# A graph network kernel: the first block of gathered rows is taken from x and multiplied by the relations after its sum

## The chip, the core and the metric

The kernel runs on one core of one Trainium2 chip. The metric is the device time of one execution in microseconds. The kernel before takes 1623.4 us, the median of three executions (1620.92 to 1623.53).

## What is computed

Four graph layers over 3125 nodes with 64 features and 103125 edges, sorted by their destination; each layer adds its result to its input and normalizes every node:

```python
msg = sum over r of (x[src] * (etypes == r)) @ weight[r]     # 16 relations
x = _layernorm(x + segment_sum(msg, dst))                     # layer 0
x = _layernorm(x + concat(mean of x[src] by dst, x) @ W.T + b)   # layer 1
x = _layernorm(x + segment_sum(x[src] * edge_weight, dst))    # layer 2
x = _layernorm(x + L3(x))     # four more such sums, |differences|, a product with fc_w, PReLU
```

Only layer 0 needs the type of an edge. The sums of the later layers are products with a matrix of edge weights or of edge counts (3125 by 3125), which the kernel builds once.

## The kernel before, in words

**Head.** Everything that layer 0 can need is made first: `y_unit` (L1228) multiplies all nodes by all 16 relations on TensorE, ScalarE and VectorE copy the products out (L656, L814), and SyncE stores them in DRAM as `rel_rows`, 50,000 rows of 64 (L476). Beside it the edges' numbers are transposed to the partitions (L1246) and a few tables are worked out on VectorE: for each tile of 128 edges its first and last destination (L1254), for each frame where it goes. At the end of the head VectorE works out one flag (L892 to L915): whether the edges fall in the windows that the fast way counts on. If they do not, every engine takes a slower way.

**Two kinds of frames.** A frame is 4 tiles of 128 edges; there are 202. A **matrix frame** builds the weight and the count matrix: VectorE compares (L953, L957), ScalarE scales and copies (L699, L703), TensorE multiplies the one-hot tiles (L1330, 12 instructions a frame: 4 products in float32 of two each, 4 in bfloat16), VectorE adds the first node and copies (L932, L933), ScalarE copies the rest (L692, L693), and SyncE stores one chunk of the matrices in DRAM after the other (L487). A **row frame** makes layer 0's sum: GpSimd gathers for each of its 4 tiles 128 rows of `rel_rows` with one indirect DMA (L604), VectorE compares (L965, 4 instructions), TensorE adds the rows up by destination (L1340, 4 products of two instructions). Seven row frames are a **block** (28 tiles); there are 29 blocks, the last one of 6 frames. After each block its sum is turned to its place in `acc` (L939 to L948, L1314).

**Room.** `gathered` holds two blocks. The gather of frame k of block b waits until TensorE has used frame k of block b - 2 (`rel_done`); the very first gather waits until the last store of `rel_rows` has landed (L597).

**Order.** The order is written out by hand and is the same on all engines. A hardware loop of 12 turns (`LOOPS`) holds 16 matrix frames in two halves of `SF` = 8; the matrix frames 1 to 7 of a half bring one row frame each, frame 0 none. So 192 matrix frames and 168 row frames pass in the loop; behind it 10 matrix frames bring the 7 row frames of block 24 (`AHEAD`). Then VectorE normalizes the first 20 of 25 node columns (L1094 to L1105), SyncE waits for the last store of the matrices (L499) and lets the others into the room that the building used (`stage_free`, L510). From there TensorE runs the 27 row frames of the blocks 25 to 28 (`MID` = 25 and on) mixed with 36 slices of the product for layer 1 (L1421); SyncE loads the slices (L527). GpSimd waits for the flag ahead of the gathers of block `MID`.

**The rest** (layers 1 to 3, L1454 and L1465 above all) needs all of layer 0 and is not touched by the change.

Of the kernel before, what the change touches and what calls it, by code (L numbers as in the profile page):

```python
# [11 lines left out]
P = 128  # L12
# [45 lines left out]
assert len(AHEAD) == NF - SUMS and sum(AHEAD) == KF and ROWS == KF * (MID - 1)  # L58

# [38 lines left out]
def build(nc, x_in, src_in, dst_in, type_in, weight_in, rel_w, l1_w, l1_b, fc_w, fc_b, prelu_a, out):  # L98
    with ExitStack() as ctx:
# [66 lines left out]
        xt = body.take([P, PAIRS, P])  # L166
        assert body.at <= stage_end
        body.at = stage_end
# [29 lines left out]
        t_w = body.take([1, 3 * G])  # L198
        t_l = body.take([1, 3 * G])
# [16 lines left out]
        count_f = body.take([P, TILES])  # L216
        build_end = body.at
# [15 lines left out]
        y_t = sb("y_t", [P, COLS + P - PC])  # L233

# [34 lines left out]
        pads_set = sem("pads_set")  # L269
        src_loaded = sem("src_loaded")  # L270
# [283 lines left out]
        def _(pool):  # L554
# [23 lines left out]
            pool.memset(acc[:, 0:CH, F:D1], 0.0).then_inc(acc_made, 1)  # L578
            pool.dma_start(l1_rows[:, 0, :], l1_w[:, 0:F]).then_inc(w_loaded, 16)
# [27 lines left out]
            for b in range(MID):  # L607
                gather(b)
# [28 lines left out]
        def _(act):  # L637
# [35 lines left out]

            def stage_sums(i, half):
                act.copy(e_stage[:, half, :, :], e_all[:, bass.ds(ST * i, ST), 0:3]).then_inc(staged, 1)
# [6 lines left out]
            stage_rows(0, 0)  # L682
            act.sem_inc(evicted, 1)

# [21 lines left out]
            with act.Fori(0, LOOPS) as it:  # L706
                for j in range(2 * SF):
# [4 lines left out]
                    if j % SF == 5:  # L712
                        act.wait_ge(dsel_ready, KF * (2 * it + j // SF) + 2)
                        act.sem_inc(act_passed, 1)
                        stage_rows(2 * it + j // SF + 1, 1 - j // SF)
                    put_out(f - 1, 1 - j % 2, q, q2)
            for j in range(NF - SUMS):
                f = SUMS + j
                q, q2 = frame_sums(f, f % 2, j // SF, G * (j % SF))
                if j == 3:  # L720
                    at = ST * (2 * LOOPS + 1)
                    act.copy(e_stage[:, 1, 0:G * NF - at, :], e_all[:, at:G * NF, 0:3]).then_inc(staged, 1)
# [56 lines left out]
        def _(v):  # L779
# [14 lines left out]

            v.wait_ge(src_loaded, 48)
# [9 lines left out]
            link(v.tensor_copy(dst_f[:, :, :], dst_i[:, :, :]))  # L805
            v.wait_ge(gid_made, 1)
# [29 lines left out]

            base = dmin[:, 0:NB * NT].rearrange("p (f g) -> p f g", g=G)[:, :, 0:1]
# [48 lines left out]
            v.tensor_copy(small[:, :], ps[:, 4, 128:128 + 2 * F + 1]).then_inc(small_copied, 1)  # L886


            tiles_min, tiles_max = dmin[0:1, 0:NF * G], dmax[0:1, 0:NF * G]
            bases = tiles_min.rearrange("o (f g) -> o f g", g=G)[:, :, 0:1].to_broadcast([1, NF, G])  # L890
            for k, bound in enumerate((tiles_min, tiles_max)):
                v.tensor_tensor(t_v[:, k, :].rearrange("o (f g) -> o f g", g=G), bound.rearrange("o (f g) -> o f g", g=G), bases, ALU.subtract).then_inc(spread_step, 1)  # L892
            v.tensor_tensor(t_g[:, 0:NF - 1], dmin[0:1, G:G * NF:G], dmin[0:1, 0:G * (NF - 1):G], ALU.subtract)
            v.tensor_scalar(t_g[:, NF - 1:NF], dmin[0:1, G * (NF - 1):G * (NF - 1) + 1], -1.0, float(N - 1), ALU.mult, ALU.add).then_inc(spread_step, 1)
            v.tensor_tensor(t_p[:, 0:NB - 1], dmin[0:1, NT:NB * NT:NT], dmin[0:1, 0:(NB - 1) * NT:NT], ALU.subtract)
            v.tensor_scalar(t_p[:, NB - 1:NB], dmin[0:1, (NB - 1) * NT:(NB - 1) * NT + 1], -1.0, float(N - 1), ALU.mult, ALU.add).then_inc(spread_step, 1)
            for s, (a, b) in enumerate(SUB):
                v.memset(t_l[:, s:s + 1], -float(a))
                v.memset(t_l[:, G + s:G + s + 1], float(b - 1))
# [649 lines left out]
```

## Time and profile before

| | |
|---|---|
| median of three runs | 1623.4 us |
| the profiled execution | 1624.14 us, of which the trace spans 1622.4 us |
| TensorE / VectorE / ScalarE / GpSimd busy | 1267.0 / 856.9 / 786.7 / 800.0 us |
| first gather starts, last gather starts | 57.9 us, 1090.0 us |
| first and last matrix frame on TensorE | 70.2 us, 967.4 us |
| last row frame of layer 0 ends on TensorE | 1105.3 us |

All times inside the trace count from its start. The stages overlap: the gathers begin at the end of the head, and the row frames of the last four blocks run beside the first product of layer 1.

### The profile page before, as it was taken

The page shows a single profiled execution, that of the slowest core. Times are in us where ns is not written, and L with a number is a line of the kernel's source. Part 1 is how long each engine was busy: PE and PEld are TensorE (multiplying, and loading weights), DVE is VectorE, ACT ScalarE, POOL GpSimd, SP SyncE. Part 2 cuts the span into 40 slices and gives each one's busy share as a digit, 9 for nine tenths or more (in the row PEclk, how much of TensorE's full clock was granted, in tenths as well). Part 3 has the DMA queues.
Part 4 walks back from the last instruction along what each step waited for, and adds up shares of the span by engine and source line. Part 5 has one row for each costly group of instructions (what it writes and reads, how often), then busy time and mean ns, then how long its engine had stood idle before and what let it go on. Part 6 is the DMA issues. An engine that isn't in the chain of part 4 may idle for free.

```text
span 1622.4 us, 27166 instructions
## 1 busy us (share of the span) xinstructions
PE 1267.0 (78%) x7594; PEld 914.9 (56%) x7595; DVE 856.9 (53%) x3124; ACT 786.7 (48%) x1595; POOL 800.0 (49%) x842
## 2 busy tenths in 40 slices
PE   6587776777777777777677774998697999999994
PEld 3376665666666666666566663555344555555564
DVE  4787778878687787868687772222202000000033
ACT  4487777878687787878687871000001000000001
POOL 2477777777777777777777777760000000000000
PEclk9799999999899998989898895899798999999996
DMA  9348767678697877877896769898997787878740
GB/s 284 132 68 127 121 97 116 105 118 122 106 132 115 119 106 106 124 112 115 115 136 102 114 106 200 326 395 322 420 372 276 296 324 307 328 304 326 305 158 20
DMA packets 235679, 307.36 MB, mean 189 GB/s; under 512 B 189184, under 2 KB 192532, under 8 KB 235524
## 3 DMA queue, kind: packets, MB, share of 16 engines
q1 hardware_dynamic: 206444, 278.38, 66.1%
q0 software_dynamic: 26176, 26.63, 9.6%
q10 hardware_dynamic: 2904, 0.94, 0.4%
q14 instruction: 137, 1.12, 0.3%
q8 instruction: 18, 0.29, 0.1%
HBM read 211.95 MB, written 93.91 MB: 189 GB/s over the span
## 4 chain that ended last, share of the span: by engine, by line
PE 39%; POOL 18%; DMA 14%; issue 10%; DVE 9%; ACT 4%; SPq 2%; DVEq 1%; ACTq 1%; POOLq 0%
POOL body L604 18%; PE ps L1454 18%; PE ps L1330 7%; DMA body<-rel_rows,body 7%; DMA body<-weights_t 5%; PE ps L1421 5%; PE ps L1340 3%; ACT body L699 2%; DVE body L957 2%; PE ps L1465 2%; DVE body L953 2%; SPq L487 2%; DVE body L965 1%; PE ps L1521 1%; PE ps L1228 1%
## 5 line engine op out<-in xcount | busy, mean ns | idle before, releaser
L604 POOL DMA_INDIRECT body<-rel_rows,body x806 | 787.8, 977 | 245.9 <-issue 239.8
L1330 PE MATMUL ps<-body 128*128 128x175 f32 (+5 forms) x2418 | 493.3, 359 | 188.3 <-ACT body L699 170.9
L1330 PEld LDWEIGHTS ps<-body 128*128 128x128 f32 (+1 forms) x2418 | 382.6, 174 | 267.1 <-issue 215.7
L699 ACT ACTIVATE body<-body 128x175 f32<-128x175 bf16 (+3 forms) x808 | 327.6, 477 | 143.0 <-DVE body L957 134.1
L1454 PE MATMUL ps<-body 128*64 128x375 f32 (+1 forms) x2250 | 365.3, 463 | 33.9 <-DVE body L1105 23.5
L1454 PEld LDWEIGHTS ps<-body 128*64 128x64 f32 x2250 | 180.4, 136 | 215.3 <-issue 143.4
L1340 PE MATMUL ps<-body 128*128 128x65 f32 x1612 | 224.7, 286 | 58.2 <-DMA body<-rel_rows,body 54.9
L1340 PEld LDWEIGHTS ps<-body 128*128 128x128 f32 x1612 | 212.6, 205 | 84.5 <-issue 70.9
L957 DVE TENSOR_SCALAR body<-body 128x175 bf16<-128x175 f32 (+3 forms) x808 | 238.3, 355 | 0.7 <-issue 0.5
L692 ACT COPY body<-ps 128x950 f32 x203 | 197.4, 972 | 65.1 <-DVE body L933 64.7
L965 DVE TENSOR_SCALAR body<-body 128x128 f32<-128x128 f32 x806 | 180.1, 300 | 82.5 <-PE ps L1340 80.7
L730 ACT COPY y_t<-ps 128x375 f32<-128x375 f32 (+1 forms) x45 | 20.2, 449 | 368.9 <-PE ps L1454 368.9
L953 DVE TENSOR_SCALAR body<-body 128x128 f32<-128x128 f32 x808 | 181.2, 302 | 25.3 <-issue 21.9
L1187 DVE COPY body<-ps 128x1024 f32<-128x1024 f32 x4 | 4.9, 1224 | 310.3 <-PE ps L1454 310.3
L932 DVE TENSOR_TENSOR body<-body,ps 128x50 f32 x203 | 49.9, 246 | 156.6 <-PE ps L1330 152.0
L933 DVE COPY body<-ps 128x475 f32 x203 | 131.8, 649 | 0.1
L703 ACT CAST body<-body 128x512 bf16<-128x512 f32 x202 | 121.8, 603 | 0.0
L693 ACT COPY body<-ps 128x475 f32 x203 | 113.8, 561 | 0.0
L1421 PE MATMUL ps<-body 128*64 128x375 f32 (+1 forms) x450 | 84.9, 485 | 0.2 <-issue 0.2
L1421 PEld LDWEIGHTS ps<-body 128*64 128x64 f32 x450 | 35.0, 141 | 36.0 <-issue 29.9
L757 ACT COPY y_t<-ps 128x375 f32<-128x375 f32 (+1 forms) x9 | 4.0, 449 | 94.9 <-PE ps L1421 94.9
L1170 DVE TENSOR_TENSOR x<-ps,body 128x1600 f32<-128x1600 f32 x1 | 1.8, 1823 | 84.5 <-PE ps L1465 84.5
(183 smaller groups left out, 478.2 us busy)
## 6 DMA issues: line engine op xcount, KB each, us to landing
body<-weights_t SPq DMA_DIRECT2D x140, 937.5 KB, 8.0
weights_t<-body SPq DMA_DIRECT2D x120, 312.5 KB
counts_t<-body SPq DMA_DIRECT2D x120, 312.5 KB
body<-counts_t SPq DMA_DIRECT2D x40, 937.5 KB, 8.9
body<-rel_rows,body POOLq DMA_INDIRECT x806, 6.2
rel_rows<-body SPq DMA_DIRECT2D x12, 1024.0 KB, 5.9
body<-weights_t_last SPq DMA_DIRECT2D x25, 312.5 KB, 5.5
weights_t_last<-body SPq DMA_DIRECT2D x5, 312.5 KB
```

The lines of the kernel that those rows point to most:

```text
L604: pool.indirect_dma_start(out=gathered[:, b % 2, G * k + s, 0:F], out_offset=None, in_=y_dram[:, :], in_offset=bass.IndirectOffsetOnAxis(a ...
L692: act.copy(stage[:, :, :, bass.ds(q + 1, FW - 1)], frame)
L699: last = act.activation(key_w[:, b, KO[s]:KO[s] + KW[s]], key_b[:, b, KO[s]:KO[s] + KW[s]], ACT.Copy, scale=e_stage[:, half, s0 + s, 2:3])
L703: act.copy(sel_b[:, b, :, :], sel_f[:, b, :, :]).then_inc(sel_ready, 1)
L933: v.tensor_copy(stage[:, 1, :, bass.ds(q2 + 1, FW - 1)], ps[:, 2 * b + 1, 0:FC].rearrange("p (d c) -> p c d", c=CH)[:, :, 1:FW]).then_inc( ...
L953: last = v.tensor_scalar(sel_f[:, b, s, :], iota_f[:, 0:P], e_stage[:, half, s0 + s, 0:1], None, ALU.is_equal)
L957: last = v.tensor_scalar(key_b[:, b, KO[s]:KO[s] + KW[s]], iota_f[:, CH * SUB[s][0]:CH * SUB[s][1]], e_stage[:, half, s0 + s, 1:2], None, ...
L965: last = v.tensor_scalar(dsel[:, b, s, :], iota_f[:, 0:P], to(s), None, ALU.is_equal)
L1330: last = pe.matmul(ps[:, 2 * b + m, CH * SUB[s][0]:CH * SUB[s][1]], sel[:, b, s, :], key[:, b, KO[s]:KO[s] + KW[s]], start=(s == 0), stop= ...
L1340: last = pe.matmul(ps[:, 6 + half, 0:D1], dsel[:, b, s, :], gathered[:, half, G * k + s, :], start=(k == 0 and s == 0), stop=(last_one and ...
L1421: last = pe.matmul(o, x1[:, c, :], m[:, :, ci, :], start=(c < ends[0] + 2), stop=(c >= ends[1] - 2))
L1454: last = pe.matmul(o, x[:, c, :], m[:, 0:blocks, ci, :], start=(c < 2), stop=(c >= CH - 2))
```

## The change

**Block 0.** Its 28 tiles no longer gather from `rel_rows` but from `x` (28 indirect DMAs on GpSimd, near the start of the program, ahead of the 12 loads of the small weights that GpSimd issues too). The list of source nodes is loaded first on SyncE, converted on VectorE, transposed on TensorE and copied back as integers. Later, ahead of the first matrix frame, VectorE makes for each tile a one-hot comparison of 20 nodes by 16 relations (`z_sel`, 320 columns; fewer for the first three tiles, 496 for the last), and TensorE sums the tile's rows into 128 nodes by 16 relations over 65 rows (64 features and a one), that is, four banks. The four banks are copied out by ScalarE and VectorE, and 16 products with the relations (`rel_one`) give the block's sum.

**Order.** `SF` goes from 8 to 9, `LOOPS` from 12 to 11: a turn holds 18 matrix frames and 14 row frames (the frames 0 and 8 of each half bring none). In the loop run the blocks 1 to 22. Behind it 4 matrix frames bring the 7 row frames of block 23. `MID` goes from 25 to 24, so 34 row frames are left for the stage beside layer 1's product (27 before). GpSimd gathers 23 blocks ahead of its wait for the flag, block 24 and on behind it.

**Flag.** The instructions that work out the flag move on VectorE from ahead of the loop to behind it, ahead of the 4 last matrix frames; four instructions join them (do block 0's tiles fall in their windows?).

```diff
-SF = 8
+SF = 9
-LOOPS = 12
-ROWS = 2 * KF * LOOPS
-AHEAD = [0, 1, 1, 0, 1, 1, 0, 1, 1, 1]
-MID = NB - 4
+LOOPS = 11
+ROWS = 2 * KF * LOOPS + KF
+AHEAD = [2, 2, 2, 1]
+MID = NB - 5
+ZS, ZB, ZW = 4, 11, 20
+Z_NODES = [(max(ZS * t - ZB, 0), ZS * t - ZB + ZW if t < NT - 1 else P) for t in range(NT)]
+ZN = 512 // RELS
...
 # SyncE, first instruction
+            sp.dma_start(z_src[:, :], src_in[0:NT * P].rearrange("(t p) -> t p", p=P)).then_inc(z_src_loaded, 16)
 # GpSimd, ahead of the loads of the small weights
+            pool.wait_ge(z_idx_made, 1)
+            for t in range(NT):
+                pool.indirect_dma_start(out=z_rows[:, t, 0:F], out_offset=None, in_=x_in[:, :],
+                                        in_offset=bass.IndirectOffsetOnAxis(ap=z_idx[:, t:t + 1], axis=0)).then_inc(rows_landed[0][t // G], 16)
...
-            for b in range(MID):
+            for b in range(1, MID):
                 gather(b)
             pool.wait_ge(flag_ready, 1)
...
 # ScalarE
+            act.copy(rel_one[0:F, :, 0:F], rel_sb[0:F, :, :]).then_inc(z_one_step, 1)
...
+            act.wait_ge(z_summed, 1)
+            act.copy(z_sums[0:D1, 0:2 * ZN, :].rearrange(FLAT), ps[0:D1, 0:2, :].rearrange(FLAT)).then_inc(z_copied, 1)
 # VectorE: head
+            v.tensor_copy(z_src_f[:, :], z_src[:, :]).then_inc(z_step, 1)
+            v.wait_ge(z_put, 1)
+            v.tensor_copy(z_idx[:, :], ps[:, 7, 0:NT]).then_inc(z_idx_made, 1)
...
+            v.scalar_tensor_tensor(out=z_key_f[:, :], in0=dst_f[0:NT, 0, :], scalar=float(RELS), in1=scr_f[0:NT, 0, :], op0=ALU.mult, op1=ALU.add).then_inc(z_step, 1)
+            v.memset(rel_one[0:D1, :, :], 0.0).then_inc(z_one_step, 1)
 # VectorE: ahead of the loop, where the flag was worked out
+            v.tensor_copy(z_key[:, :], ps[:, 4, 384:384 + NT]).then_inc(z_key_made, 1)
+            for t, (a, b) in enumerate(Z_NODES):
+                if t >= 2:
+                    v.wait_ge(z_used, t - 1)
+                v.tensor_scalar(z_sel[:, t % 2, 0:RELS * (b - a)], iota_f[:, 0:RELS * (b - a)], float(RELS * a), z_key[:, t:t + 1], ALU.add, ALU.is_equal).then_inc(z_sel_ready, 1)
+            v.wait_ge(z_summed, 1)
+            v.tensor_copy(z_sums[0:D1, 2 * ZN:P, :].rearrange(FLAT), ps[0:D1, 2:4, :].rearrange(FLAT)).then_inc(z_copied, 1)
+            v.wait_ge(z_through, 1)
...
 # TensorE, ahead of the loop
+            for t, (a, b) in enumerate(Z_NODES):
+                pe.wait_ge(z_sel_ready, t + 1)
+                if t % G == 0:
+                    pe.wait_ge(rows_landed[0][t // G], 16 * G)
+                for bank in range(a // ZN, -(-b // ZN)):
+                    c, d = max(a, ZN * bank), min(b, ZN * bank + ZN)
+                    last = pe.matmul(ps[0:D1, bank, RELS * (c - ZN * bank):RELS * (d - ZN * bank)], z_rows[:, t, :],
+                                     z_sel[:, t % 2, RELS * (c - a):RELS * (d - a)], start=bank not in banks, stop=(t == NT - 1), skip_group_check=True)
+                last.then_inc(z_used, 1)
...
+            pe.wait_ge(z_copied, 2)
+            for r in range(RELS):
+                last = pe.matmul(ps[:, 6, 0:D1], z_sums[0:D1, :, r], rel_one[0:D1, r, :], start=(r == 0), stop=(r == RELS - 1))
+            last.then_inc(z_through, 1)
```

## Rows read from the trace of the kernel before

**Rows 1.** Page, groups of instructions: busy us, mean ns, idle before and its cause.

```profile
L604 POOL DMA_INDIRECT body<-rel_rows,body x806 | 787.8, 977 | 245.9 <-issue 239.8
...
L1340 PE MATMUL ps<-body 128*128 128x65 f32 x1612 | 224.7, 286 | 58.2 <-DMA body<-rel_rows,body 54.9
```

**Rows 2.** Waits of GpSimd: us in total, times, longest.

```profile
POOL body L597 <- DMA rel_rows<-body: 43.8, 1, 43.8
```

**Rows 3.** Instructions of line 604 alone: ns of one, first and last start.

```profile
L604 POOL DMA_INDIRECT body<-rel_rows,body x806: 940/944/1913, 57.9 to 1090.0; - x162
...
DMA to landing us min/median/max: 2.3/6.2/11.5
```

**Rows 4.** Timeline of TensorE, sixth turn of the loop: start, us, idle before.

```profile
424.39 2.21 PE L1330 MATMUL ps<-body 128*128 128x175 f32 x12 [1.63 <-ACT body L699]
...
430.46 6.97 PE L1330 MATMUL ps<-body 128*128 128x175 f32 x24 [3.02 <-ACT body L699]
...
440.31 2.21 PE L1330 MATMUL ps<-body 128*128 128x175 f32 x12 [2.04 <-ACT body L699]
...
464.21 2.20 PE L1330 MATMUL ps<-body 128*128 128x175 f32 x12 [0.65 <-ACT body L699]
467.57 2.21 PE L1330 MATMUL ps<-body 128*128 128x175 f32 x12 [1.15 <-DVE body L933]
...
471.95 2.20 PE L1330 MATMUL ps<-body 128*128 128x175 f32 x12 [1.33 <-ACT body L699]
```

**Rows 5.** The same timeline around a shorter seam, and where the thirteenth turn would begin.

```profile
711.94 3.52 PE L1330 MATMUL ps<-body 128*128 128x175 f32 x12 [1.76 <-ACT body L699]
...
725.95 3.86 PE L1330 MATMUL ps<-body 128*128 128x175 f32 x12 [1.65 <-ACT body L699]
...
930.71 5.83 PE L1330 MATMUL ps<-body 128*128 128x175 f32 x24
```

**Rows 6.** Timeline of all engines, end of the head.

```profile
56.07 0.79 PE L1297 MATMUL ps<-body 1*128 1x129 f32 x2
...
57.89 1.95 DVE L892 TENSOR_TENSOR body<-body 1x808 f32<-1x808 f32 x2
...
64.84 0.14 DVE L915 TENSOR_SCALAR tab_flag<-body 1x1 int32<-1x1 f32 x1
...
65.98 1.01 DVE L953 TENSOR_SCALAR body<-body 128x128 f32<-128x128 f32 x4 [0.66 <-DVE body L918]
...
70.18 6.22 PE L1330 MATMUL ps<-body 128*128 128x175 f32 x24 [12.43 <-ACT body L699]
```

**Rows 7.** Timeline, nearest work to the new sums, copies and products.

```profile
28.04 1.22 DVE L814 COPY body<-ps 128x1024 f32<-128x1024 f32 x1 [2.15 <-PE ps L1228]
...
31.62 1.68 PE L1254 MATMUL ps<-body 128*128 128x420 f32 x4
```

**Rows 8.** Busy time by stretch: PE, PEld, DVE, ACT, POOL, granted clock, DMA share, GB/s.

```profile
20.00:40.00 20.00, 18.13 (x80) 7.69 (x76) 12.38 (x14) 12.82 (x15) 0.00 (x0) 1.00 1.01 403
...
70.00:74.00 4.00, 3.82 (x12) 3.10 (x13) 0.88 (x4) 3.89 (x9) 3.09 (x4) 0.50 0.11 28
74.00:78.00 4.00, 3.50 (x22) 2.85 (x20) 3.42 (x15) 1.44 (x2) 3.08 (x4) 0.96 0.15 30
...
300.00:600.00 300.00, 222.13 (x1312) 191.41 (x1311) 237.15 (x937) 234.15 (x486) 228.96 (x234) 0.93 0.80 118
...
1040.00:1080.00 40.00, 39.94 (x247) 22.20 (x248) 10.33 (x45) 1.89 (x4) 30.21 (x32) 1.00 1.02 395
```

**Rows 9.** Chain that ended last, end of the matrices and last row frame: start, us.

```profile
972.22 0.64 SPq L487
...
1002.00 0.02 SPq L510
...
1102.45 1.04 PE ps L1340 x8
...
1104.71 0.60 PE ps L1340 x4
```

More of the change, by code:

```diff
@@ L166, in build @@
         xt = body.take([P, PAIRS, P])
+        z_src = body.take([NT, P], I32)
+        z_src_f = body.take([NT, P])
+        z_key_f = body.take([NT, P])
         assert body.at <= stage_end
+        body.restart()
+        z_sums = body.take([P, P, RELS])
+        assert body.at <= 3 * TG * P * 4
+        body.at = 3 * TG * P * 4
+        rel_one = body.take([P, RELS, D1])
+        assert body.at <= 5 * TG * P * 4
         body.at = stage_end
@@ L197, in build @@
         t_v = body.take([1, 2, NF * G])
-        t_w = body.take([1, 3 * G])
-        t_l = body.take([1, 3 * G])
+        t_w = body.take([1, 3 * G + 2])
+        t_l = body.take([1, 3 * G + 2])
+        t_z = body.take([1, 2 * NT])
         t_x = body.take([1, 2])
@@ L216, in build @@
         count_f = body.take([P, TILES])
+        z_sel = body.take([P, 2, ZC])
+        z_idx = body.take([P, NT], I32)
+        z_key = body.take([P, NT])
         build_end = body.at
@@ new lines, in _ @@
+            for s, (a, b) in enumerate(SUB):
+                v.memset(t_l[:, s:s + 1], -float(a))
+                v.memset(t_l[:, G + s:G + s + 1], float(b - 1))
+            for k, most in enumerate((FW - 1, PC - 1, 0, 0, ZB, ZW - ZB - 1)):
+                v.memset(t_l[:, 2 * G + k:2 * G + k + 1], float(most)).then_inc(spread_step, 1)
+            v.scalar_tensor_tensor(out=t_z[:, 0:NT], in0=iota_f[0:1, 0:NT], scalar=float(ZS), in1=dmin[0:1, 0:NT], op0=ALU.mult, op1=ALU.subtract)
+            v.scalar_tensor_tensor(out=t_z[:, NT:2 * NT], in0=iota_f[0:1, 0:NT], scalar=-float(ZS), in1=dmax[0:1, 0:NT], op0=ALU.mult, op1=ALU.add).then_inc(spread_step, 1)
@@ L1255, in bounds @@
                 last.then_inc(bound_put, 1)
-            for u in range(8):
+            for u in range(2):
+                y_unit(u)
+            pe.wait_ge(z_idx_made, 1)
+            for u in range(2, 8):
                 y_unit(u)
@@ L1300, in _ @@
                 wait_y_copied(pe, u)
+            pe.wait_ge(z_ones, 1)
+            banks = set()
+            for t, (a, b) in enumerate(Z_NODES):
[6 more added lines that the diff above has]
+                                     z_sel[:, t % 2, RELS * (c - a):RELS * (d - a)], start=bank not in banks, stop=(t == NT - 1), skip_group_check=True)
+                    banks.add(bank)
+                last.then_inc(z_used, 1)
+            pe.wait_ge(z_used, NT)
+            pe.sem_inc(z_summed, 1)
+            pe.wait_ge(z_copied, 2)
+            pe.wait_ge(z_one_step, 3)
+            for r in range(RELS):
+                last = pe.matmul(ps[:, 6, 0:D1], z_sums[0:D1, :, r], rel_one[0:D1, r, :], start=(r == 0), stop=(r == RELS - 1))
+            last.then_inc(z_through, 1)
+            pe.wait_ge(z_through, 1)
+            pe.sem_inc(rel_done, KF + 2)
             def zero(bank, width):
```

127 lines of the change are left out of this document (73 added, 54 removed).

## The prediction

> **What bounds the kernel now.** I began with the costliest groups and the waits, since they say whether an engine ever waits. GpSimd's gathers do not: 806 of them, and nearly all idle time before them is its own issue, 239.8 us, 0.3 each [rows 1]. First start 57.9, last 1090.0 us [rows 3], so a gather costs (1090.0 - 57.9) / 805 = 1.282 us and a row frame of four 5.13 us. Only ahead of the first does GpSimd wait, 43.8 us for the stores of `rel_rows` [rows 2].
>
> The timeline of TensorE gives the other pace. Between two seams of the loop the matrix frames run free: 440.31 to 471.95 is 31.64 us for 8 frames with 7 row frames, and the frame without a row frame takes 467.57 - 464.21 = 3.36 us [rows 4]. At a seam all engines stand still for a moment: 424.39 to 440.31 is 15.9 us for four frames that would take about 11.8 (two at 4.0, one at 3.4, one at 4.4) [rows 4]. That seam loses 4.1 us, a short one (711.94 to 725.95) some 2.2 [rows 5]. A turn of the loop would so take 2 x 31.6 + 2.2 to 4.1 = 65.5 to 67.4 us, but takes (930.71 - 70.18) / 12 = 71.7 us [rows 5, 6]: 14 row frames at 5.13. **The gathers set the loop's pace.** Behind it (1002 to 1105 us) they don't: TensorE is busy for 39.94 of 40 us [rows 8].
>
> **The spine of the sum** is the end of the last row frame, 1104.71 + 0.60 = 1105.3 us [rows 9]. The remaining 517.1 us need all of layer 0 and stay. I look for the new value of 1105.3.
>
> **Part 1, block 0 leaves GpSimd's long stream.** 28 gathers run before the stream, in GpSimd's wait of 43.8 us: some 6 us (index list loaded, turned, copied) + 28 x 1.28 = 42 us. The 12 small loads issued behind them end at 49 us instead of 12; the products that need them start at 55, so 0 to 2 us late. The stream has 778 gathers: -28 x 1.282 = -35.9 us, if it never waits. The gathers' bytes fall beside stores that fill the DMA engines from 20 to 40 us [rows 8], so I let the stream and the head begin 1 us late (0 to 4). It begins at 59, and reaches the end of block 23 at 59 + 644 x 1.282 = 884.6 us.
>
> **Part 2, the new sums ahead of the loop.** The small products end at 56.07 + 0.79 = 56.9 [rows 6]; four copies and the first comparison bring the first new matmul to about 59. The windows hold 9 + 13 + 17 + 24 x 20 + 31 = 550 nodes, times 16 = 8800 columns. Nearest price: 2 products of 420 float32 columns in 1.68 us, 2.0 ns a column [rows 7], so 17.6 us, and 0.6 for the 15 windows that cross a bank. The granted clock was 0.50, its lower level (1.2 GHz), up to 74 us and 0.96 after it, when TensorE had begun again at 70.18 [rows 6, 8]: 4 us at half pace cost 2 more. Sums: 20.2 us. VectorE's comparisons (some 0.35 us each, in two buffers) hide beside them. Copies of two banks: 1.2 us [rows 7]. Sixteen products of 65 columns: four cost 1.04 us [rows 9], so 4.2 us. VectorE's start as before 1.0. That is 59 + 20.2 + 1.2 + 4.2 + 1.0, about 86, with the head's 1 us **87 us** for VectorE's first matrix frame, 65.98 before [rows 6]: +21. It includes the gain of the flag, which stood there from 57.89 to 64.98. Lower end 83 (no late head, full clock); upper end 102 (lower clock throughout).
>
> **Part 3, the loop.** Per half 9 frames with 7 row frames: 31.64 + 3.36 = 35.0. Two halves and a seam of 3.5: 73.5 us, against 14 x 5.13 = 71.8 of gathers. **The bound changes**: the frames are now slower than the gathers, by little. 11 turns: 808.5 us, ends at 87 + 808.5 = 895.5. With seams of 2.2 or 4.1, 881 to 902; and two frames running without row frames may cost 3.5 each, +3. Filling the room holds nothing up: the gathers lead the row frames by 25 to 45 us, the room is 14 x 5.13 = 72.
>
> **Part 4, the flag behind the loop.** Its instructions take 64.98 - 57.89 = 7.1 us [rows 6], the four more 0.7 by their like. Ready at 895.5 + 7.8 = 903.3. Queued behind on VectorE: the last 4 matrix frames. And on GpSimd the wait for the flag stands ahead of block 24: it arrives at 884.6 and **waits 19 us**, which the trace of before, with the flag at 65, doesn't show. From there 134 gathers: last start 903.8 + 133 x 1.282 = 1074.3, landed 7.2 later (issue and the median landing, 6.2 [rows 3]), last row frame 0.6: **1082.1**.
>
> **Part 5, the stage behind the matrices, by TensorE.** Frame 198 on TensorE 4.2 us behind VectorE (as 65.98 to 70.18 [rows 6]): 907.5. Three frames with two row frames, 4.0 + 0.9 each, and 4.8 from the last to the store: 927. Last store to free room 1002.0 - 972.2 = 29.8 [rows 9]: 957. Slices and row frames as before, 1105.3 - 1002.0 = 103.3, and 7 more row frames at 1.04 [rows 9] = 7.3: **1067.6**. Later than that is the gathers' 1082.1, so they end the stage, 23.2 us earlier than 1105.3.
>
> **Sum.** 1622.4 - 23.2 = 1599.2, and 1.7 outside the span = 1600.9 for the profiled execution; its 1624.1 stood 0.7 above the median, so 1600.2. I add 1 us for GpSimd's branch behind the flag: **1601 us**. Inside this case S (first frame) of 83 to 92 and a turn of 72.5 to 74.5 give 1586 to 1617.
>
> A rule is weighed here. The trace shows a loss at each seam, whatever engine was ahead [rows 4, 5]; I priced it per seam, 11 instead of 12, at 3.5 us. The Trainium skill, "Runtime: NRT & Kernel Launch", section "Instruction fetch mechanics", has the engines' instruction memory as a queue of two lines filled in order, with no cache that a loop would profit from. By that rule the price hangs on the jump, as I took it. Were it one of length, a body 9/8 as long would cost 3.9 a seam, 4.8 us more in all, 1606.
>
> **Rivals.**
> (a) *GpSimd never waits at the flag*, since the frames run as fast as the gathers (short seams, sums done early: flag at 885). Then the last gather starts at 59 + 777 x 1.282 = 1055 and lands by 1063, TensorE's 1067.6 less up to 19 lies below, and the stage ends at 1063 to 1068: 1105.3 - 37 to 42, 1582 to 1586 us. For it: the gap is only 19 us. Against: both short seams and the short head are needed. Chance 0.17.
> (b) *The frames' own pace, slower than before.* The free stretch I used is the first half of a turn; if the second half's longer frames are the engines' own and not the gathers', then the two added frames add fully: 71.7 + 2 x 3.36 = 78.4 a turn, the flag at 87 + 862.7 + 7.8 = 957.5, the stage's end at 1136.3: +31, 1654 us. It decides from a turn of 75.6 us, where the flag comes at 926.5 and the end at 1105.3 again. Against: in second halves TensorE waits for the gathered rows by name, 54.9 us in all [rows 1], and both halves have the same work. Chance 0.12, of which 0.02 lands within no change.
> (c) *The new sums or the head are dear*: clock at its lower level throughout (+15), or columns dearer: +9 to +15, 1610 to 1616, with the head's delays up to 1623. Chance 0.11.
> (d) *VectorE holds up the early gathers.* In the loop, where VectorE is busy for 237 of 300 us [rows 8], a gather's median is 944 ns, its longest 1913 [rows 3]. If each early one took the longest, 28 x (1.91 + 0.3) = 62 us from 6, the sums would begin at 68, +9 us: 1610 us. Chance 0.03. The rule behind it is in the Trainium skill, "SBUF - State Buffer", section "Who interferes with whom": one lock on the port pair that VectorE and GpSimd share, so that descriptors are not written beside some copies. By the 3.1 us that this page gives for a DMA so held up, an estimate is 28 x 3.4 = 95 us and 1643 us; the gathers in the loop, at a median of 944 ns, do not agree.
> (e) *The change doesn't do what it says*: an edge outside its window would set the flag and start the slow way, hundreds of us. In the reference's inputs block 0's tiles start at nodes 0, 3, 7, 11 ... 104, all inside; block 24 starts at node 2611, past the 2500 that are needed. Chance 0.02.
> The forecast's own case: 0.55.
>
> **How the numbers follow.** Likeliest: 1601. The range leaves out (b), (e) and the outermost of (a): 1584 to 1626. About 0.2% (3 us) is what a measurement here can tell from no change. Faster than 1620: 0.53 of the forecast's case, 0.17 of (a), 0.07 of (c), 0.03 of (d) = 0.80. Within: 0.02 + 0.02 (b) + 0.03 (c) = 0.07. Slower: 0.10 (b), 0.01 (c), 0.02 (e) = 0.13.
>
> **What would show it.** Gathers of `x` between 6 and 42 us; first matrix frame on VectorE at 87 (83 to 102); a turn of 73.5 us with hardly a wait for gathered rows in it; one wait of GpSimd for VectorE's flag of about 19 us near 885; last gather start near 1074; last row frame near 1082. Wrong I am if a turn takes over 75.6 us, if GpSimd's wait at the flag is missing, or if TensorE runs without a gap up to the last row frame.

## The result, and the profile after

| | before | after |
|---|---|---|
| median, us | 1623.45 (1620.92 to 1623.53) | 1700.45 (1698.24 to 1710.46) |
| ratio to before | 1 | 1.049, 95% interval 1.045 to 1.053 |
| span of the profiled execution, us | 1622.4 | 1698.7 |
| first matrix frame on VectorE | 65.98 | 89.44 |
| loop, us a turn | 71.7 (16 frames) | 82.6 (18 frames) |
| first work behind the last turn, VectorE | | 997.56 |
| end of the last row frame | 1105.3 | 1183.9 |

The forecast was 1601 us and faster. The kernel became slower by 4.9%. The work behind the last row frame is as it was (517.1 us before, 1698.7 - 1183.9 = 514.8 after), so the loss lies ahead of it: 1183.9 - 1105.3 = 78.6 us.

The head came nearly as forecast. The timeline of the changed kernel (start, duration, engine, line, operation; in brackets the idle time before it and its releaser):

```profile
40.45 0.95 POOL L617 DMA_INDIRECT y_t<-x,body  x1 [0.30 <-issue]
...
60.64 18.99 PE L1387 MATMUL ps<-body,y_t 128*65 128x144 f32 x86 [1.78 <-DVE body L947]
...
81.03 7.04 PEld L1396 LDWEIGHTS ps<-body 65*128 65x128 f32 x32 [2.26 <-DVE body L949]
81.03 7.23 PE L1396 MATMUL ps<-body 65*128 65x65 f32 x32 [1.41 <-DVE body L949]
...
89.44 0.76 DVE L987 TENSOR_SCALAR body<-body 128x128 f32<-128x128 f32 x3 [0.95 <-PE ps L1402]
```

The last gather of `x` ends at 41.4 us, the sums take 19 us, and only the sixteen products are dearer than I had them, 7.2 us for 4.2.

The loop did not come as forecast. From 89.44 to 997.56 are 908.1 us for 11 turns, 82.6 each, where 73.5 stood in the sum. The groups of page part 5 (busy, mean ns of one, idle before them and what ended most of it) show no operation of the loop that is slower than before, [rows 1] for GpSimd's:

```profile
L644 POOL DMA_INDIRECT body<-rel_rows,body x778 | 763.9, 982 | 354.1 <-issue 261.7
L1428 PE MATMUL ps<-body 128*128 128x175 f32 (+5 forms) x2418 | 486.8, 356 | 302.2 <-ACT body L745 287.7
...
L745 ACT ACTIVATE body<-body 128x175 f32<-128x175 bf16 (+3 forms) x808 | 327.6, 477 | 207.8 <-DVE body L991 133.9
```

The waits between 100 and 960 us (engine, line, releaser: us in total, times, longest) show what is new. Before:

```profile
POOL body L604 <- issue: 199.3, 654, 0.3
PE ps L1340 <- DMA body<-rel_rows,body: 54.9, 33, 5.4
DVE body L953 <- issue: 21.9, 10, 3.6
ACT body L699 <- issue: 8.2, 3, 2.8
```

After:

```profile
POOL body L644 <- issue: 176.5, 579, 0.3
POOL body L644 <- PE ps L1438: 91.2, 23, 18.6
ACT body L745 <- issue: 72.7, 6, 17.0
DVE body L987 <- issue: 50.4, 8, 9.8
```

TensorE's wait for gathered rows is gone, GpSimd now waits for room behind TensorE, and ScalarE and VectorE wait for "issue", that is for nothing that another engine does, up to 17.0 us at a time. (The view puts a wait down to "issue" only where no engine's work ended within 1 us of its end. So it can put part of the same stops down to the engine that finished last, and the sums of issue are a lower bound of the stops.) These long waits of issue stand at one place, where the hardware loop jumps back. The worst one:

```profile
248.68 11.52 SPq L522 DMA_DIRECT2D counts_t<-body  x5
...
259.56 0.97 DVE L987 TENSOR_SCALAR body<-body 128x128 f32<-128x128 f32 x4 [7.78 <-issue]
...
270.55 1.62 ACT L745 ACTIVATE body<-body 128x175 f32<-128x175 bf16 x4 [17.00 <-issue]
...
272.32 4.96 PE L1428 MATMUL ps<-body 128*128 128x175 f32 x18 [18.18 <-ACT body L745]
```

And a mild one, between two stores:

```profile
406.93 11.33 SPq L522 DMA_DIRECT2D counts_t<-body  x5
...
432.61 1.62 ACT L745 ACTIVATE body<-body 128x175 f32<-128x175 bf16 x4 [4.76 <-issue]
...
434.38 6.69 PE L1428 MATMUL ps<-body 128*128 128x175 f32 x24 [6.01 <-ACT body L745]
```

In the first the seam falls on a chunk store that SyncE is issuing, in the second it comes 7 us behind one.

What the engines wait for stands in the DMA queues. The queue of instructions in the 22 us of the worst seam, and in the 22 us behind it (packets, MB, share of the DMA engines' time):

```profile
q14 instruction: 5, 0.04, 0.7%
```

```profile
q14 instruction: 1, 0.01, 0.1%
```

Of the five packets of 8 KB two come before VectorE starts again at 259.56, and three more before or as ScalarE does, at 270.55. At each of the ten seams four to six such packets come between the stop and just behind ScalarE's start. The store whose issue ends at 260.2 keeps the DMA engines full for longer; they empty just as ScalarE comes back (busy PE, PEld, DVE, ACT, POOL, granted clock, DMA share, GB/s):

```profile
264.00:268.00 4.00, 0.00 (x0) 0.00 (x0) 0.10 (x1) 0.00 (x0) 2.84 (x3) 0.50 1.10 177
270.00:273.00 3.00, 0.68 (x2) 0.71 (x3) 0.00 (x0) 2.45 (x6) 2.11 (x3) 0.50 0.12 27
```

The granted clock read 0.50 there, the lower of its two levels (1.2 GHz), while TensorE stood idle; what that adds to a seam was not measured.

The ten seams cost TensorE 113.6 us in all, 11.4 on average. Where the first engine stopped (its first start behind the jump less its wait), against the issue of the nearest store, gives an order; all ten seams of after, and two of the eleven of before:

| the engine stops | store's issue | TensorE idle |
|---|---|---|
| after, 251.8 | 245 to 260 | 18.2 |
| after, 583.2 | 576 to 591 | 16.5 |
| after, 911.5 | 910 to 925 | 15.9 |
| after, 163.0 | 162 to 177 | 12.9 |
| after, 669.6 | 656 to 671 | 12.2 |
| after, 344.5 | 327 to 342 | 9.6 |
| after, 830.7 | 833 to 849 | 9.3 |
| after, 502.2 | 505 to 520 | 7.0 |
| after, 425.7 | 403 to 418 | 6.0 |
| after, 752.8 | 731 to 746 | 6.1 |
| before, 783.6 | 761 to 775 | 4.5 |
| before, 424.2 | 397 to 412 | 3.0 |

Within an issue a stop costs 12 to 18 us, 2 us ahead of one or 3 us behind its end 7 to 10, and 7 us behind it 6. The kernel before has the same order within itself: its four stops 7 to 9 us behind an issue cost TensorE 3.4 to 4.5 us, the seven at 11 to 15 us behind one 1.3 to 3.2.

A chunk's counts are complete each 8.08 frames (202 frames for 25 chunks). A turn of 16 frames is just under two chunks, so before, the seams always met the stores at nearly the same place, 7 to 15 us behind the issue of one. A turn of 18 frames is 2.23 chunks, and the seams wander over the stores.

Outside the seams the frames run as forecast. VectorE's start of the third frame of a turn (frame 2, counted from 0), of frame 11, and of frame 2 of the next turn, with a seam in the second stretch alone:

```profile
277.97 0.87 DVE L987 TENSOR_SCALAR body<-body 128x128 f32<-128x128 f32 x4
...
313.69 0.87 DVE L987 TENSOR_SCALAR body<-body 128x128 f32<-128x128 f32 x4
...
362.11 0.87 DVE L987 TENSOR_SCALAR body<-body 128x128 f32<-128x128 f32 x4
```

The first stretch, nine frames with seven row frames, takes 35.7 us here and 35.0 on average of the eleven turns (34.6 to 35.7); the second takes 48.4 here. Six frames in a second half take 24.7 us on average, six in a first half 23.8.

Behind the loop, the flag and the end of the stage:

```profile
1006.77 1.10 POOL L644 DMA_INDIRECT body<-rel_rows,body  x1 [32.91 <-issue]
...
1175.41 1.94 PE L1438 MATMUL ps<-body 128*128 128x65 f32 x8 [6.51 <-DMA body<-rel_rows,body]
...
1182.91 0.99 PE L1438 MATMUL ps<-body 128*128 128x65 f32 x4
```

GpSimd waits 32.9 us for the flag, and the gathers end the stage, as Part 4 had it, 102 us later than there.

### The profile page after: what moved, and what is told of

Same layout as the page of the kernel before. It is cut to its first block, busy times and chain, and to the rows that moved or that the text cites. A ratio compares the mean times of both kernels' runs of the same rounds, so it can differ in the third digit from the quotient of the medians.

```text
span 1698.7 us, 27278 instructions
## 1 busy us (share of the span) xinstructions
PE 1274.2 (75%) x7653; PEld 913.7 (54%) x7654; DVE 863.6 (51%) x3134; ACT 787.8 (46%) x1592; POOL 805.1 (47%) x843
## 3 DMA queue, kind: packets, MB, share of 16 engines
q14 instruction: 126, 1.03, 0.2%
## 4 chain that ended last, share of the span: by engine, by line
PE 45%; DVE 18%; issue 14%; DMA 8%; ACT 7%; DVEq 3%; SPq 3%; ACTq 2%; POOL 1%; POOLq 0%; PEldq 0%
PE ps L1552 17%; PE ps L1428 13%; ACT body L745 6%; DVE body L991 6%; DMA body<-weights_t 5%; PE ps L1519 4%; DVE body L987 4%; DVE body L999 3%; PE ps L1438 2%; SPq L522 2%; PE ps L1563 2%; DVEq L476 2%; DMA counts_t<-body 2%; PE ps L1299 1%; PE ps L1387 1%
## 5 line engine op out<-in xcount | busy, mean ns | idle before, releaser
L644 POOL DMA_INDIRECT body<-rel_rows,body x778 | 763.9, 982 | 354.1 <-issue 261.7
L1428 PE MATMUL ps<-body 128*128 128x175 f32 (+5 forms) x2418 | 486.8, 356 | 302.2 <-ACT body L745 287.7
L1428 PEld LDWEIGHTS ps<-body 128*128 128x128 f32 (+1 forms) x2418 | 377.7, 172 | 385.0 <-issue 335.1
L1552 PE MATMUL ps<-body 128*64 128x375 f32 (+1 forms) x2250 | 366.6, 464 | 33.6 <-DVE body L1174 23.5
L991 DVE TENSOR_SCALAR body<-body 128x175 bf16<-128x175 f32 (+3 forms) x808 | 234.1, 350 | 1.9 <-issue 1.5
L999 DVE TENSOR_SCALAR body<-body 128x128 f32<-128x128 f32 x778 | 173.8, 300 | 93.8 <-PE ps L1438 92.4
L1438 PE MATMUL ps<-body 128*128 128x65 f32 x1556 | 208.8, 280 | 9.7 <-DMA body<-rel_rows,body 6.5
L1438 PEld LDWEIGHTS ps<-body 128*128 128x128 f32 x1556 | 200.2, 201 | 28.7 <-issue 23.7
L987 DVE TENSOR_SCALAR body<-body 128x128 f32<-128x128 f32 x808 | 181.5, 297 | 56.8 <-issue 50.4
L773 ACT COPY y_t<-ps 128x375 f32<-128x375 f32 (+1 forms) x45 | 20.2, 449 | 369.9 <-PE ps L1552 369.9
L1519 PE MATMUL ps<-body 128*64 128x375 f32 (+1 forms) x450 | 89.4, 494 | 0.2 <-issue 0.2
L1239 DVE TENSOR_TENSOR x<-ps,body 128x1600 f32<-128x1600 f32 x1 | 1.8, 1825 | 85.5 <-PE ps L1563 85.5
```

Of the source, the lines that this page charges most:

```text
L644: pool.indirect_dma_start(out=gathered[:, b % 2, G * k + s, 0:F], out_offset=None, in_=y_dram[:, :], in_offset=bass.IndirectOffsetOnAxis(a ...
L987: last = v.tensor_scalar(sel_f[:, b, s, :], iota_f[:, 0:P], e_stage[:, half, s0 + s, 0:1], None, ALU.is_equal)
L991: last = v.tensor_scalar(key_b[:, b, KO[s]:KO[s] + KW[s]], iota_f[:, CH * SUB[s][0]:CH * SUB[s][1]], e_stage[:, half, s0 + s, 1:2], None, ...
L999: last = v.tensor_scalar(dsel[:, b, s, :], iota_f[:, 0:P], to(s), None, ALU.is_equal)
L1428: last = pe.matmul(ps[:, 2 * b + m, CH * SUB[s][0]:CH * SUB[s][1]], sel[:, b, s, :], key[:, b, KO[s]:KO[s] + KW[s]], start=(s == 0), stop= ...
L1438: last = pe.matmul(ps[:, 6 + half, 0:D1], dsel[:, b, s, :], gathered[:, half, G * k + s, :], start=(k == 0 and s == 0), stop=(last_one and ...
```

## The experiments

**Theory.** At each jump back of the loop VectorE and ScalarE have to fetch their instructions over the DMA engines, and a chunk store in flight delays that; the frame order of the change lets stores and jumps meet. **Rivals**: the fetch is dear by the body's length alone; the new block 0 or the flag's place carries the loss; the frames' own pace with nine matrix frames to a half.

In the experiments' jobs the kernel before took 1639 to 1663 us, so ratios are compared, not times. Their traces differ from the first two in one thing that bears on the theory: a chunk store is issued in 15 to 20 us, not 14 to 17. No trace of the kernel before itself was kept there.

**Stores taken out of the loop, changed kernel.** In the loop each store writes 16 of 128 partitions, and all are written once more behind it, from buffers that hold later chunks by then; the matrices are wrong. Only the loop is read; the whole takes 2275.6 us.

```diff
-def store(i, at, done):
+def store(i, at, done, rows=P):
...
-    sp.dma_start(block_view(to, i)[cg], stage[:, m, CI * cg:CI * cg + CI, at:at + BLK]).then_inc(done, 16)
+    sp.dma_start(block_view(to, i)[cg][0:rows], stage[0:rows, m, CI * cg:CI * cg + CI, at:at + BLK]).then_inc(done, 16)
...
-store(i, FW + BLK * (i % 2), blk_stored)
+store(i, FW + BLK * (i % 2), blk_stored, 16)
+for i in range(CH):
+    store(i, FW + BLK * (i % 2), blk_stored)
+    sp.wait_ge(blk_stored, STORE * (CH + i) + STORE)
```

> The changed kernel, but while the matrices are built each store of a chunk writes only 16 of its 128 partitions; all chunks are stored in full again behind the loop, so the total is longer by far and only the loop is read (the output is not the reference's). In the changed kernel a turn of 18 frames takes (997.6 - 89.4) / 11 = 82.6 us, of which some 12 are lost at its seam, and ScalarE and VectorE wait there for nothing that the profile names ('issue', 17.0 and 9.8 us at most). Theory A, the loop's jump back needs instructions that are fetched by the same DMA engines which the stores fill: the seam falls to about 4 us and a turn to 73 to 75 us. Theory B, the body is longer and its fetch costs that by itself: the turn stays at 80 us or more.

Timeline at a seam, and ScalarE's wait between 100 and 960 us:

```profile
328.34 1.62 ACT L748 ACTIVATE body<-body 128x175 f32<-128x175 bf16 x4 [4.28 <-issue]
...
330.11 4.12 PE L1431 MATMUL ps<-body 128*128 128x175 f32 x12 [5.53 <-ACT body L748]
```

```profile
ACT body L748 <- issue: 43.8, 10, 4.9
```

All ten seams are now alike, 5.2 to 6.1 us on TensorE. A turn takes (873.20 - 175.58) / 9 = 77.5 us, between what the two theories expected. So the stores are what makes seams uneven and long, 5 us a turn; but without them a turn is still 4.0 over my 73.5. The free stretch is as in the changed kernel (35.1 us), so what is left lies at the seam.

**The same in the kernel before** (2256.0 us; the same part written twice).

> The kernel before with the same small stores in the loop (output not the reference's, total longer). Control for the run above. Theory A: its seams already fall between two stores, so a turn stays at 71.7 us, set by the gathers, with seams of 2 to 4 us. Theory B: the same 71.7. A turn clearly below 71.7 would say that the stores slow the gathers too.

VectorE's waits between 100 and 960 us, and ScalarE at a seam:

```profile
DVE body L956 <- PE ps L1333: 11.9, 6, 2.2
DVE body L956 <- issue: 10.3, 5, 2.2
```

```profile
350.79 1.62 ACT L702 ACTIVATE body<-body 128x175 f32<-128x175 bf16 x4 [3.84 <-DVE body L960]
```

A turn takes (919.34 - 67.23) / 12 = 71.0 us. The engines stop at each seam here too: VectorE 22.2 us in eleven seams (24.7 in the kernel before, with its full stores), ScalarE 2.9 to 3.9 us each, for 3.9 to 4.9 with 18 frames. The view gives ScalarE's stops to VectorE, whose comparison ended last. From the first stop to ScalarE's start pass 4.6 to 4.9 us with 16 frames and 6.0 to 6.7 with 18, both without stores. So a small part, some 1.4 us a seam, hangs on the body. Which property of it (instructions, bytes, where it begins) no run separates. TensorE's idle at these seams, 0.2 to 3.4 us for 5.2 to 6.1, can't be set against it: the gathers set this kernel's pace, and a row frame stands ahead of each of its seams, where the body of 18 has none.

**The frame order alone, on the kernel before**: halves of 9 frames, old block 0, old place of the flag.

```diff
-SF = 8
+SF = 9
-LOOPS = 12
+LOOPS = 11
-AHEAD = [0, 1, 1, 0, 1, 1, 0, 1, 1, 1]
-MID = NB - 4
+AHEAD = [2, 2, 2, 1]
+MID = NB - 6
...
-                    if k >= 0:
+                    if 0 <= k < KF:
...
```

> The kernel before with the new order alone: 11 turns of 18 matrix frames and 14 row frames, 7 row frames beside the last 4 matrix frames; block 0 is still gathered from rel_rows, the flag still worked out ahead of the loop, 41 row frames (blocks 23 to 28) left for the later stage. Theory A and theory B both: a turn of about 82 us, loop ends at 66 + 908 = 974 us, stage ends 30 + 20 + 103 + 15 later, about 1146 against 1105: 1660 us or more, slower than before. If instead block 0's new sums spoil the loop (their code, their buffers), this kernel keeps turns of 74 us: loop ends at 880, gathers end at 1091 as before, about 1622 us.

1719.33 us, ratio 1.046 (1.041 to 1.050).

```profile
POOL body L604 <- PE ps L1338: 96.3, 19, 21.4
ACT body L699 <- issue: 92.7, 7, 17.5
DVE body L951 <- issue: 55.4, 8, 9.9
```

A turn takes (1008.70 - 67.76) / 11 = 85.5 us, for the 82 expected. The order alone costs what the whole change costs, with the same three waits. Neither the new block 0 nor the flag's place is needed for the loss.

**The other way round: the changed kernel with the old order of frames.**

```diff
-SF = 9
+SF = 8
-LOOPS = 11
+LOOPS = 12
-AHEAD = [2, 2, 2, 1]
-MID = NB - 5
+AHEAD = [0, 1, 1, 0, 1, 1, 0, 1, 1, 1]
+MID = NB - 3
...
```

> The changed kernel with the order of before: 12 turns of 16 matrix frames and 14 row frames; block 0 from x as in the change, so blocks 1 to 24 run in the loop, block 25 beside the last 10 matrix frames, 20 row frames are left. Theory A: the seams fall between the stores again (a chunk is finished every 8.08 frames), lose 2 to 4 us each, and the gathers set the pace of 71.7 a turn once their lead is used up. Loop and tail end with block 25's gathers, 60 + 700 x 1.282 = 957 us, last store issued near 975, the stage ends at 975 + 30 + 103 - 7 = 1101 against 1105: about 1619 us. Theory B also gives short seams, as the body is the old one. If the sums of block 0 were what slows the loop: over 1660 us.

1670.58 us, ratio 1.017 (1.012 to 1.021).

```profile
DVE body L989 <- issue: 59.1, 10, 9.6
...
ACT body L745 <- issue: 13.9, 3, 6.1
```

Two thirds of the loss are back, not all as expected. The seams are more alike again, but they lie nearer to the stores than in the kernel before. The loop's first stop, ahead of VectorE's start at 162.15, comes 4 us behind a store's issue (133 to 152), where it was 11 us behind one before: the first turn is shorter (66 us from the loop's start to the stop, 69 before), and the issue takes longer (18 us, 15 before). All eleven stops lie 1 to 10 us behind an issue, and TensorE stands for 4 to 11 us. A turn takes (903.56 - 93.86) / 11 = 73.6 us. Here, with 16 frames, a stop 6 to 7 us behind an issue costs 5.0 to 7.3 us; in the changed kernel, with 18, one 7 us behind cost 6: the place of seam and store counts far more than the body.

**Stores moved onto the seams, kernel before.** Each store but the last begins two frames later.

```diff
-                sp.wait_ge(evicted, frames)
+                sp.wait_ge(evicted, sp.snap(frames + 2) if i < CH - 1 else frames)
```

> The kernel before; SyncE begins the store of each chunk 2 frames (about 9 us) later than it could, nothing else. There the seams of the loop fall just ahead of a store and just behind the one before; now the store before is still in flight at most seams. Theory A (instruction fetch queues behind the stores): seams grow from 2 to 4 us to 6 to 10, a turn from 71.7 to 74 to 78 us, and the kernel is 1.5 to 4% slower. Theory B (length of the body): seams and turns as before, ratio within 0.5% of 1. If the turns grow and the seams don't, the room of the stage is what holds (VectorE would wait for SyncE by name).

1830.13 us, ratio 1.112 (1.108 to 1.116), far more than expected. A seam, and the waits:

```profile
399.48 8.97 SPq L487 DMA_DIRECT2D counts_t<-body  x3
...
415.96 0.88 DVE L953 TENSOR_SCALAR body<-body 128x128 f32<-128x128 f32 x4 [9.20 <-issue]
...
420.14 1.62 ACT L699 ACTIVATE body<-body 128x175 f32<-128x175 bf16 x4 [12.25 <-issue]
...
421.91 2.50 PE L1330 MATMUL ps<-body 128*128 128x175 f32 x6 [12.66 <-ACT body L699]
```

```profile
DVE body L953 <- issue: 88.4, 10, 10.0
DVE body L932 <- SPq L499: 87.7, 9, 14.4
ACT body L699 <- issue: 73.6, 6, 14.8
```

Nothing in the loop's body was touched, and every seam, its stop now in the last 5 us of an issue or 1 us behind it, costs TensorE 7 to 15 us instead of 1.3 to 4.5. The late stores also leave no room in the stage (87.7 us of waits for SyncE), so the 11% is two costs, and only the waits of issue, 162 us for 30, speak to the theory.

**The flag's work moved ahead**, changed kernel: the same 33 lines stand behind VectorE's copy of the new sums, beneath the sixteen products.

```diff
+            tiles_min, tiles_max = dmin[0:1, 0:NF * G], dmax[0:1, 0:NF * G]
...
+            v.sem_inc(flag_ready, 1)
```

> The changed kernel with the flag worked out on VectorE where it waits for the 16 products of block 0 (7.4 us), ahead of the loop. GpSimd's wait of 32.9 us in front of block 24 goes; VectorE has 7.6 us less between the loop and its last 4 frames. The last row frame stands at 1183.8 us by the gathers; by TensorE alone it would be some 8 us earlier, and that moves up by 7.6 more: 12 to 16 us gained, the ratio about 1.040 instead of 1.049. If the flag's wait were the main loss: 30 us or more gained.

1724.46 us, ratio 1.046 (1.040 to 1.053), not to be told from 1.049, nor from the 1.040 expected. GpSimd's wait for the flag is gone. Its wait for room between 100 and 960 us was 91.2 us in the changed kernel (121.6 in the repetition at the end of this section), and is:

```profile
POOL body L644 <- PE ps L1438: 112.4, 26, 19.6
```

So it is not a loss of 30 us or more.

**Without the hardware loop.** On TensorE, ScalarE and VectorE the eleven turns are written out; instructions and order stay.

```diff
-            with act.Fori(0, LOOPS) as it:
+            for it in range(LOOPS):
...
-            with v.Fori(0, LOOPS) as it:
+            for it in range(LOOPS):
...
-            with pe.Fori(0, LOOPS) as it:
+            for it in range(LOOPS):
```

> The changed kernel with the hardware loop of VectorE, ScalarE and TensorE written out as straight code (11 turns one after the other), same instructions in the same order, no jump. Theory A (the jump back makes the engines fetch their code anew, behind the stores): no seam is left, a turn takes 70 us of frames or 71.8 of gathers, the loop's part ends near 870 us and the stage near 1064 (gathers) to 1072: about 40 us under the kernel before, ratio 0.97 to 0.98. Theory B (the amount of code that is fetched costs it): the same code is fetched once more, turns stay at 80 us or more and the ratio at 1.04 to 1.06.

1615.72 us, ratio 0.983 (0.977 to 0.989). A second time, in another job:

> The kernel with the turns written out and the flag's work left behind the matrices, once more. In the runs so far it stood at 0.983 of the kernel before, with that at 1644 us, and the one with the flag ahead at 0.974, with the kernel before at 1663 us: two jobs, so the difference may be the job's. Theory (the flag's place is worth what GpSimd's wait of 38.6 us held up at the end): the ratio is 0.980 to 0.986 again, above the 0.977 at which the other's interval ends. Rival (the difference is the job's): the ratio moves with the time of the kernel before, 0.974 if that is near 1663 us.

1616.29 us, ratio 0.985 (0.982 to 0.989). The kernel before took 1639 us in this job, so the run can't tell the theory from the rival. The first gained less than the forecast 0.97 to 0.98: a turn takes (914.5 - 89.6) / 11 = 75.0 us. Its waits between 100 and 960 us:

```profile
POOL body L644 <- issue: 229.4, 627, 38.6
DVE body L966 <- SPq L534: 32.6, 13, 5.6
```

and the window 160 to 190 us, first of the changed kernel, then of this one (busy PE, PEld, DVE, ACT, POOL, granted clock, DMA share, GB/s):

```profile
160.00:190.00 30.00, 13.70 (x57) 10.87 (x55) 12.21 (x49) 12.63 (x26) 22.95 (x24) 0.60 0.91 134
```

```profile
160.00:190.00 30.00, 19.23 (x103) 16.15 (x101) 21.32 (x84) 21.21 (x44) 22.98 (x24) 0.83 0.99 131
```

ScalarE's and VectorE's long waits of issue are no longer in the list; where the jumps were, VectorE doesn't stop at all (0.0 us at all ten places). And yet the DMA engines are as full (0.99 for 0.91), and the code comes over them in the same amount: the page's two instruction queues moved 1.38 MB, in the changed kernel, where the turn is written once and not eleven times, 1.34. So a loop's body is fetched anew in each turn, and it is the jump that exposes the fetch, not the amount. This is the strongest run: the change's whole loss turns into a gain by an edit that alters no instruction of the work. (Written out, the number of the turn is a constant, so some work on registers goes as well. The free stretch didn't gain by it, 37.1 us for 35.0.)

**The kernel before without the loop.**

> The kernel before with its loop written out in the same way. Its turns are set by the gathers, which GpSimd issues outside any loop, so both theories give little: a turn stays at 71.7 us, ratio 0.995 to 1.003. If it gains 1% or more, the loop before was not bound by the gathers alone.

1625.52 us, ratio 0.989 (0.984 to 0.993), more than expected; a turn takes 71.8 us, as before. Its seams' waits are gone, and TensorE waits for gathered rows for longer instead:

```profile
PE ps L1340 <- DMA body<-rel_rows,body: 94.2, 50, 5.4
```

In one job with the changed kernel without a loop: 1615.72 / 1625.52 = 0.994. What the change was worth with no seams is some 10 us, with ranges that overlap (1611 to 1626, 1622 to 1630).

**No loop, flag ahead.**

> The changed kernel with both of its costs taken out: the turns written out on TensorE, ScalarE and VectorE instead of a hardware loop, and the flag's work placed behind VectorE's copy of the new sums, beneath the sixteen products. The turns alone gave 0.983; there GpSimd still waited 38.6 us for the flag and the last gathered rows ended the stage, near 1098. Theory (seams are the loss, and with them gone the flag's wait becomes what is late): GpSimd's wait for the flag is gone, block 24's gathers start some 25 to 39 us earlier, and the stage ends by TensorE, 8 to 20 us earlier: ratio 0.971 to 0.978. Rival (the flag's place costs nothing, as it seemed with the loop in place, where GpSimd only waited elsewhere): GpSimd's wait for room grows by what the flag's falls, and the ratio stays at 0.981 to 0.985.

1620.28 us, ratio 0.974 (0.971 to 0.977), with the kernel before at 1663 us. The ratio is in the theory's range, but the trace is against the theory. GpSimd no longer waits for the flag, and yet the last row frame is not earlier; the last line of the row frames on TensorE, first without the flag moved, then with it:

```profile
1097.98 1.08 PE L1438 MATMUL ps<-body 128*128 128x65 f32 x4 [0.67 <-DMA body<-rel_rows,body]
```

```profile
1108.53 0.66 PE L1438 MATMUL ps<-body 128*128 128x65 f32 x4
```

In place of the flag VectorE waits more for room in the stage (50.6 us for 32.6) and the end is TensorE's. The better ratio is for the most part a slower kernel before in that job: the three measured medians without a loop and with halves of 9 lie at 1616, 1616 and 1620 us, while the kernel before moved from 1639 to 1663. Whether the flag's place gains anything stays open; no run shows the 8 us that were expected.

**No loop, flag ahead, halves of 8**:

> The same without a loop, but with the frame order of the kernel before: 24 halves of 8 frames with 7 row frames each, block 24's and 25's rows shared as there. What stays of the change is block 0 alone. Theory: with no seams the order of the frames hardly matters; what differs is where the 7 row frames and the two frames without row frames stand. Ratio 0.970 to 0.985, within 0.8% of the one with halves of 9. Rival (the order of halves of 9 is dear for another reason than the loop's jump, such as two frames without row frames side by side): this one is faster by more than 1%.

1625.55 us, ratio 0.978 (0.975 to 0.981), 0.3% behind the one with halves of 9 in the same job. With no jump the order of frames hardly counts.

**The changed kernel once more, in that job:**

> The changed kernel itself, unedited, on the chip of the experiments, for a comparison in the same job: ratio 1.045 to 1.053 as on the first chip if its loss does not hang on the chip; seams on TensorE again between 6 and 18 us long with a mean near 11, in ScalarE's waits for issue some 70 us.

1751.53 us, ratio 1.053 (1.050 to 1.056), with 85.1 us of ScalarE's waits of issue in the same window and ten seams of 7.2 to 19.2 us on TensorE, 13.6 on average, longer than expected. The loss does not hang on the first chip.

## Why the prediction was wrong

**Part 1 held.** Gathers of `x` to 41.4 us (42 in the sum), GpSimd's stream from 60.3 (59). Most took 0.95 us and the longest 1.36: rival (d) did not show. The Trainium skill, "SBUF - State Buffer", section "A bandwidth-pool intuition that's wrong (but worth ruling out)", gives some 3.1 us for a DMA held up by a VectorE copy; none of the 28 took that long.

**Part 2 held but for one term.** Sums 19.0 us for 20.2, first matrix frame at 89.44 for 87. The products took 7.2 us for 4.2. I had priced them as matmuls of 65 columns; the rows above show weight loads (PEld) without a gap, 7.04 us for 32, 220 ns each, 2 loads to a product. They, not the columns, set the pace, and the granted clock doesn't: a load began each 0.22 us both with the clock at 1.00 (to 84 us) and at 0.50 (from 86 us). The weight loads of the row frames (L1438) begin each 0.11 us; why the new ones take twice that, no run shows.

**Part 3 failed, and with it the forecast.** It had 35.0 us for each free half and 3.5 for a seam. The free half was right, 35.0 in the trace. The seam was not: 82.55 - 2 x 35.03 = 12.5 us a turn for 3.5. These 9.05 us (82.55 for 73.5) in 11 turns are 99.6 us, and with the head's 2.4 the rest of the sum holds: 1082.1 + 99.6 + 2.4 = 1184.1, and the last row frame ended at 1183.9. Of the 12.5 the run with small stores leaves 7.5 (77.5 - 70); the other 5 are the stores'. Why even a quiet seam costs 7.5 is shown in part only, by the 1.4 us of the longer body.

I took 3.5 as a mean of two seams of before [rows 4, 5] and let it stand under the change. (Between 424.39 and 440.31 stand three frames, not four; the 11.8 us is the sum of three, 4.0, 3.4 and 4.4, so the loss of 4.1 is rightly read.) I had seen that all engines stop there, and did not ask what they wait for; the view named it, "issue", and SyncE's stores in the same timeline were never laid beside the seams. Had I done so, I would have seen each seam 7 to 15 us behind a store, in step with it, and that 18 frames to 8.08 break the step.

The rule that I weighed there, the Trainium skill's "Runtime: NRT & Kernel Launch", section "Instruction fetch mechanics", I read for the queue of two lines only and asked whether the price is one of jump or of length. The runs answer: the jump (without it VectorE doesn't stop), and the body's length by little (6.0 to 6.7 us from stop to ScalarE's start with 18 frames, 4.6 to 4.9 with 16, both without stores). What I left out was the DMA engines' load. The same section has the sentence that mattered: "Branching breaks sequential prefetch." It says that a taken branch out of the window forces a fetch by DMA before execution can go on. The traces agree, with four to six instruction packets at each jump, and add what the wait hangs on: TensorE idle for 1.3 to 6 us with no full store issued in the 7 us before, up to 18 with one in flight.

**Part 4 held as a mechanism.** GpSimd waited once at the flag, 32.9 us for the forecast's 19, since the loop ended 102 us late while GpSimd, held up by room on the way, came 89 us late to the flag (973.9 for 884.6). From the first gather of block 24 the sum gives 1006.77 + 133 x 1.282 + 7.2 + 0.6 = 1185.1, and it was 1183.9. "Filling the room holds nothing up" was wrong: 91.2 us of GpSimd's waits, as a turn of 82.6 us is slower than its gathers' 71.8. That cost nothing in itself, as GpSimd had to wait for the flag in any case.

**Part 5**: the gathers ended the stage, as forecast.

**Rivals.** (b) had the right side: slower from a turn of 75.6 us. It had the wrong mechanism, since the second halves' frames are hardly slower than the first ones' (24.7 us for 23.8 in six frames; the engines' own pace is 70, not 78.4), and at 0.12 too small a chance. The number that I should have doubted was the one that the sign hung on: 73.5 to 75.6 is 2.1 us a turn, less than one seam. Without the loop a turn took 75.0 and the kernel won, by less than forecast. By the forecast's own sum that turn gives 1082.1 + 11 x 1.5 = 1098.6, and its last row frame ended at 1099.1. The 75.0 are the two free halves, 70, and VectorE's waits for room in the stage, 3.0 a turn; the other 2 are not accounted for.

## What to carry to other kernels

A hardware loop's jump is an operation with a price that hangs on what the DMA engines do at that moment. Before a change to the number of steps in a body, lay the seams beside the big stores and work out whether they keep step; if the code can be written out, try that first, and judge the change without the loop. And where a forecast's sign hangs on one term, range that term over everything that happens around it, not over two samples of the old phase.

## What the hardware showed that I had not expected

- At a jump back TensorE stood idle for 1.3 to 4.5 us in the kernel before, 5.2 to 6.1 with a body of 18 frames and almost no stores, and 6.0 to 18.2 with stores in the changed kernel. In code written out, beside equally full DMA engines, VectorE didn't stop at these places.
- VectorE and ScalarE stop one after the other: in the worst seam VectorE came back at 259.56 and ScalarE at 270.55, after 7.8 and 17.0 us. Two instruction packets came before the first return (from 257.3 us) and three more up to the second (the last at 270.6). The trace doesn't say which engine a packet is for, so why the later one waits so much longer is not settled.
- The instruction queue of page part 3 shows none of it: 137 packets and 1.12 MB before, 126 and 1.03 after, 0.3 and 0.2% of the DMA time. A wait of 17 us can hide behind a queue that looks idle; the packets show when one asks for the queues of the seam's few microseconds alone.
- Weight loads of 65 x 128 float32 for the new products began each 220 ns, at either level of the granted clock, and were the bound of their 7.2 us; those of the row frames, 128 x 128, began each 110 ns.
